# Four attention and MLP blocks on eight cores: all key tiles of a mix multiplied in one step instead of three

## Chip, cores and metric

The kernel runs on one Trainium2 chip, on its 8 cores. Each core computes one of the 8 batch elements, with no traffic between cores. The metric is the device time in microseconds of the slowest core.

## What is computed

The input of a core is x (256 by 512) and a context (256 by 512). It passes through four layers: l0, a cross attention over channels (head dimension 16, 512 queries and 512 keys); l1, an attention over rows (head dimension 32, 256 queries and keys) with an MLP; l2, an attention over channels (head dimension 64, 512 queries and keys), with a layer norm behind it; l3, a self attention (l3s), a cross attention (l3c) and an MLP. There are 16 heads everywhere, in float32. Cut to an attention and what follows it:

```python
attn = jnp.einsum('bhdi,bhdj->bhij', q, k) * scale
attn = jax.nn.softmax(attn, axis=-1)
out = jnp.einsum('bhij,bhdj->bhdi', attn, v).reshape(B_, Cq, Lq)
return _conv1x1(Wo, out) + bo[None, :, None] + query      # l0
...
hidden = out @ cproj_w + cproj_b + hidden_states           # l1
y = gelu(layer_norm(hidden, ln2_w, ln2_b) @ fc_w + fc_b) @ proj_w + proj_b
return hidden + y
```

## The kernel before

All steps of the program stand in one list, PLAN, and each engine walks it and issues what belongs to it; so within an engine the order is that of the list, and engines wait for each other by semaphores that count finished steps.

An attention block is cut into units. A unit is one bank of scores, 128 queries by 512 keys (or two times 128 by 256 in l1, l3s and l3c). l0 and l2 have 64 units each, the other blocks 16. A unit passes through these steps:

- score: TensorE multiplies q_stack and k_stack into one of three score banks (L1422, L1428, L1434). From the fourth unit on it waits until the exponential (or, with a mask, the maximum) of the unit three before is done.
- soft: VectorE takes the negative maximum of a row (L1120, in the masked blocks L1132), ScalarE the exponential into probs and its sum (L903). In the trace ScalarE's part is an ACTIVATE and a short read of the sum.
- turn: TensorE transposes probs by the identity in pieces of 128 by 128 (L1450), when the exponential is done.
- copy: the turned bank goes to SBUF as turned, by ScalarE (L913) or VectorE (L1142). KEPT_BY_DVE says which units VectorE takes: (4, 2) in l0 and l2, that is unit 2, 6, 10 and so on.
- mix: the turned pieces are multiplied with v (L1485), for a part of four units at a time. The keys lie in key tiles of 128, four in l0 and l2, two in the other blocks. In l0 one key tile of a part is four products of 128 by 32 weights and 128 columns, in four column groups of TensorE; in l2 it is two of 128 by 64 weights and 256 columns. A product of float32 has two records in the trace, so a mix "x8" in l0 is one key tile and "x16" two. In l0 two parts make a mix. Behind the last key tile of a mix, the inverse sums are transposed into the bank (L1491).
- sums, take, keep, keeplow: VectorE forms inverse sums (L1148, L1152); it scales the mixed bank (L1159, L1163); ScalarE rounds it (L929) and VectorE takes the rest (L1175), as the two parts of the later product.

units_plan (L137) puts these steps in order. Step number p of a block holds the score of unit p, and what is due then: the turn and copy of unit p - 3 (TURN_LAG, COPY_LAG), the mix of a part five steps after its last unit (MIX_LAG), and take, keep and keeplow 3, 4 and 5 steps later. Within a step the order is that of one list:

```python
ORDER = ["score", "turn", "mix", "copy", "sums", "take", "keep", "keeplow", "soft"]
...
        put(u, TURN_LAG, ("turn", st, u))
        put(u, COPY_LAG, ("copy", st, u))
```

So VectorE has the copy of unit p - 3 in its queue ahead of the maximum of unit p. Behind some steps of l2 stand inserts: the projections of the q, k and v of later chunks (L419 to L421, in products of three) and of the output. A chunk is 8 units of l2; its q and k go to DRAM and back into q_stack and k_stack by DMA (SyncE, L717, L722, L740). The steps due after the last unit of a block are put in a closing order of their own (`place`), in which the last two parts already stand with all their key tiles together.

GpSimd splits weights into two parts (L813, L818) throughout.

## Time and profile before

| | before |
|---|---|
| timed runs, us | 618.72, 630.92, 633.14 (median 630.92) |
| profiled execution, us | 618.69 |
| its span on the slowest core (core 4), us | 616.9 |
| spans of the eight cores, us | 609.6 to 616.9 |
| TensorE busy, share of the span | 549.2 us, 89% |
| VectorE busy | 375.6 us, 61% |
| ScalarE busy | 317.8 us, 52% |
| GpSimd busy | 313.2 us, 51% |
| mean granted TensorE clock, core 4 | 0.964 |

Around the span lie 1.8 us of the profiled execution's time. l0 runs from about 20 to 102 us, l1 from 124 to 160, its MLP to 226, l2 from 241 to 412, l3s from 449 to 490, l3c from 513 to 551, the last MLP to the end. Busy time is summed over overlapping records, and TensorE's records overlap, so the distance between the starts of two instructions tells more than the length of one. The granted clock is in shares of 2.4 GHz: 1.00 is that, 0.50 is 1.2 GHz.

### The profile page before, as it was taken

The page shows a single profiled execution, that of the slowest core. Times are in us where ns is not written, and L with a number is a line of the kernel's source. Part 1 is how long each engine was busy: PE and PEld are TensorE (multiplying, and loading weights), DVE is VectorE, ACT ScalarE, POOL GpSimd, SP SyncE. Part 2 cuts the span into 40 slices and gives each one's busy share as a digit, 9 for nine tenths or more (in the row PEclk, how much of TensorE's full clock was granted, in tenths as well). Part 3 has the DMA queues.
Part 4 walks back from the last instruction along what each step waited for, and adds up shares of the span by engine and source line. Part 5 has one row for each costly group of instructions (what it writes and reads, how often), then busy time and mean ns, then how long its engine had stood idle before and what let it go on. Part 6 is the DMA issues. An engine that isn't in the chain of part 4 may idle for free.

```text
span 616.9 us, 11636 instructions; the slowest of 8 cores (609.6 to 616.9 us)
## 1 busy us (share of the span) xinstructions
PE 549.2 (89%) x4102; PEld 437.0 (71%) x4102; DVE 375.6 (61%) x831; ACT 317.8 (52%) x800; POOL 313.2 (51%) x399
## 2 busy tenths in 40 slices
PE   4899999978888989999999999897898698778997
PEld 2676667865677779877787787565885497547975
DVE  5878885667554455566555555553569658966542
ACT  2699995476242224545535535542367636853221
POOL 5741001901549999886438455022203994114995
PEclk9999999978999999999999999899797899879999
DMA  8371400595045547865776666400048438702450
GB/s 233 119 176 28 125 1 3 141 227 197 1 84 172 171 141 229 266 202 165 198 202 181 189 178 175 132 2 1 18 138 247 147 103 215 230 1 69 141 167 34
DMA packets 38104, 84.00 MB, mean 136 GB/s; under 512 B 4256, under 2 KB 19232, under 8 KB 38048
## 3 DMA queue, kind: packets, MB, share of 16 engines
q1 hardware_dynamic: 38048, 83.28, 47.1%
q8 instruction: 33, 0.54, 0.4%
q14 instruction: 23, 0.19, 0.1%
HBM read 70.15 MB, written 13.11 MB: 135 GB/s over the span
## 4 chain that ended last, share of the span: by engine, by line
PE 61%; POOL 9%; DVE 9%; DMA 9%; issue 6%; ACT 4%; SPq 2%; POOLq 0%; ACTq 0%; DVEq 0%
POOL w_low L818 9%; PE in L419 9%; PE turn L1450 8%; PE in L420 8%; PE in L421 8%; PE mix L1485 8%; PE score L1434 5%; PE score L1422 3%; PE in L1485 3%; DMA w_raw<-in_weights 3%; PE in L1450 2%; SPq L711 2%; DMA q_stack<-scratch_q_l 1%; ACT probs L903 1%; DMA x_even<-in_x 1%
## 5 line engine op out<-in xcount | busy, mean ns | idle before, releaser
L818 POOL TENSOR_TENSOR w_low<-w_raw,w_high 128x256 fp32r<-128x256 f32 x336 | 252.0, 783 | 93.4 <-DVE w_high L1029 89.2
L813 POOL TENSOR_SCALAR w_high<-w_raw 128x1024 fp32r<-128x1024 f32 (+1 forms) x50 | 49.8, 996 | 194.5 <-PE in L421 129.0
L903 ACT ACTIVATE probs<-score,neg_max 128x512 f32<-128x512 f32 x128 | 88.8, 694 | 34.7 <-DVE neg_max L1120 33.5
L1450 PE MATMUL turn<-ident,probs 128*128 128x128 f32 x560 | 89.0, 284 | 9.2 <-ACT probs L903 8.8
L1450 PEld LDWEIGHTS turn<-ident,probs 128*128 128x128 f32 x560 | 71.0, 146 | 23.8 <-ACT probs L903 11.7
L1120 DVE TENSOR_REDUCE neg_max<-score 128x1 f32<-128x512 f32 x128 | 84.3, 681 | 3.1 <-PE score L1434 2.8
L913 ACT ACTIVATE turned<-turn 128x512 f32<-128x512 f32 x105 | 62.4, 594 | 39.1 <-PE turn L1450 39.0
L1485 PE MATMUL mix<-turned,v 128*32 128x128 f32 (+2 forms) x608 | 56.2, 348 | 3.6 <-issue 2.2
L903 ACT ACTIVATE probs<-probs,neg_max 128x256 f32<-128x256 f32 x96 | 47.8, 500 | 20.8 <-DVE neg_max L1132 20.8
L1434 PE MATMUL score<-k_stack,q_stack 128*128 128x512 f32 x128 | 44.8, 434 | 2.6 <-DMA q_stack<-scratch_q_l 2.6
L419 PE MATMUL in<-x_high,w_high 128*128 128x256 f32 (+1 forms) x132 | 38.9, 294 | 2.6 <-DVE x_low L1040 2.3
L1029 DVE CAST w_high<-w_raw 128x1024 fp32r<-128x1024 f32 x38 | 35.5, 948 | 6.7 <-DMA w_raw<-in_weights 6.6
L1142 DVE COPY turned<-turn 128x512 f32<-128x512 f32 x35 | 24.1, 690 | 25.3 <-PE turn L1450 25.1
L1132 DVE CUSTOM_DVE_ANT_0 probs<-score,mask_add 128x256 f32<-128x256 f32 x96 | 36.5, 421 | 2.8 <-PE score L1428 1.7
L420 PE MATMUL in<-x_low,w_high 128*128 128x256 f32 (+1 forms) x132 | 38.2, 290 | 0.0
L421 PE MATMUL in<-x_high,w_low 128*128 128x256 f32 (+1 forms) x132 | 38.1, 289 | 0.0
L419 PE MATMUL in<-c_high,w_high 128*128 128x256 f32 (+1 forms) x100 | 30.2, 302 | 8.2 <-DVE c_low L1035 7.5
L1078 DVE SCALAR_TENSOR_TENSOR chunk_parts<-in,cols,chunk_parts 128x256 fp32r<-128x256 f32 (+1 forms) x32 | 16.5, 547 | 33.8 <-ACT chunk_parts L873 33.8
L1485 PEld LDWEIGHTS mix<-turned,v 128*32 128x32 f32 (+1 forms) x608 | 23.0, 120 | 19.5 <-issue 14.6
L873 ACT ACTIVATE chunk_parts<-in,cols 128x256 fp32r<-128x256 f32 (+1 forms) x32 | 15.5, 522 | 38.3 <-PE in L421 20.8
L937 ACT ACTIVATE q_stack<-score,cols 128x256 fp32r<-128x256 f32 x24 | 11.4, 475 | 44.2 <-PE score L421 44.2
L1422 PE MATMUL score<-k_stack,q_stack 128*128 128x512 f32 x64 | 31.2, 489 | 2.5 <-ACT probs L903 1.2
(184 smaller groups left out, 1368.3 us busy)
## 6 DMA issues: line engine op xcount, KB each, us to landing
w_raw<-in_weights SPq DMA_DIRECT2D x82, 512.0 KB, 5.3
k_stack<-scratch_k_l SPq DMA_DIRECT2D x14, 512.0 KB, 8.1
scratch_k_l<-chunk_parts SPq DMA_DIRECT2D x8, 512.0 KB, 3.5
scratch_q_l<-chunk_parts SPq DMA_DIRECT2D x8, 512.0 KB, 3.8
q_stack<-scratch_q_l SPq DMA_DIRECT2D x14, 256.0 KB, 7.8
k_stack<-scratch_k_l SPq DMA_DIRECT2D x24, 128.0 KB, 4.8
k_stack<-scratch_k_l3c SPq DMA_DIRECT2D x16, 128.0 KB, 4.0
bias_row<-in_bias_rows SPq DMA_DIRECT2D x5, 256.0 KB, 7.0
```

The lines of the kernel that those rows point to most:

```text
L419: nc.tensor.matmul(out, lhs[0], rhs[0], start=start, stop=False)
L420: nc.tensor.matmul(out, lhs[0], rhs[1], start=False, stop=False)
L421: return nc.tensor.matmul(out, lhs[1], rhs[0], start=False, stop=stop)
L813: nc.gpsimd.tensor_scalar(high, src, 1.0, 1.0, ALU.mult, ALU.mult).then_inc(w_high, 1)
L818: ins = nc.gpsimd.tensor_tensor(low[:, at_part], src[:, at_part], raw(high)[:, at_part], ALU.subtract)
L903: ins = nc.scalar.activation(probs[:, u % PROB_SLOTS, e * st.keys:(e + 1) * st.keys], src[:, e * st.keys:(e + 1) * st.keys], ACT.Exp, scal ...
L913: nc.scalar.activation(turned[:, u % TURNED_SLOTS, :], turn_bank(st, i)[:, :], ACT.Copy).then_inc(kept_act, 1)
L1120: nc.vector.tensor_reduce(neg_max[:, u % MAX_SLOTS, 0:st.unit_tiles], s, AX.X, ALU.max, negate=True).then_inc(maxed, 1)
L1422: ins = nc.tensor.matmul(bank[:, :], q_stack[:, h % 2, a + tile * P:a + (tile + 1) * P], ks[:, a:a + COLS], start=True, stop=True)
L1434: ins = nc.tensor.matmul(bank[:, :], qs[:, b:b + P], ks[:, a:a + COLS], start=e == 0, stop=e == 1)
L1450: ins = nc.tensor.transpose(turn_bank(st, i)[:, a:a + P], probs[:, u % PROB_SLOTS, b:b + P], ident[:, :])
L1485: ins = nc.tensor.matmul(dst, v_sb[:, a:a + st.wide], moving, start=(part == 0 and j == 0), stop=(part == st.per_tile - 1 and j == st.key_ ...
```

## The change

The lag of a key tile's product no longer grows with its number. Before, key tile 0 of a part was put 5 steps after the part's last unit, tile 1 after 6 steps, tiles 2 and 3 after 7. Now all are put 5 steps after it.

```diff
         if u % st.part_units == st.part_units - 1:
             for j in range(st.key_tiles):
-                put(u, MIX_LAG + min(j, TAKE_LAG - 1), ("mix", st, u // st.part_units * st.key_tiles + j))
+                put(u, MIX_LAG, ("mix", st, u // st.part_units * st.key_tiles + j))
```

No instruction is added or removed. Only TensorE's order changes; those of VectorE, ScalarE, GpSimd and SyncE are the same row for row. Here "x4" counts products, not records of the trace.

TensorE's order in l0, from the first mix of the block on, before (a score row is one unit; "in" and "turn" in an L1450 row are the banks that turned pieces take):

```order
L1485 MATMUL in<-turned,v 32x128 x4
L1422 MATMUL score<-k_stack,q_stack 128x512
L1450 MATMUL turn<-ident,probs 128x128 x4
L1485 MATMUL in<-turned,v 32x128 x4
L1422 MATMUL score<-k_stack,q_stack 128x512
L1450 MATMUL in<-ident,probs 128x128 x4
L1485 MATMUL in<-turned,v 32x128 x8
L1422 MATMUL score<-k_stack,q_stack 128x512
L1450 MATMUL turn<-ident,probs 128x128 x4
L1422 MATMUL score<-k_stack,q_stack 128x512
L1450 MATMUL turn<-ident,probs 128x128 x4
L1485 MATMUL in<-turned,v 32x128 x4
```

The same place now:

```order
L1485 MATMUL in<-turned,v 32x128 x16
L1422 MATMUL score<-k_stack,q_stack 128x512
L1450 MATMUL turn<-ident,probs 128x128 x4
L1422 MATMUL score<-k_stack,q_stack 128x512
L1450 MATMUL in<-ident,probs 128x128 x4
L1422 MATMUL score<-k_stack,q_stack 128x512
L1450 MATMUL turn<-ident,probs 128x128 x4
L1422 MATMUL score<-k_stack,q_stack 128x512
L1450 MATMUL turn<-ident,probs 128x128 x4
L1485 MATMUL in<-turned,v 32x128 x16
```

The second and third mix rows moved up into the first, which has 16 products. Between two mixes stand four scores and four turns with nothing else among them.

TensorE's order in l2, at the last part in front of a round without inserts, before (64x256 is a product of 64 weight columns and 256 moving ones; L1491 transposes inverse sums):

```order
L1485 MATMUL mix<-turned,v 64x256 x2
L1434 MATMUL score<-k_stack,q_stack 128x512 x2
L1450 MATMUL turn<-ident,probs 128x128 x4
L1485 MATMUL mix<-turned,v 64x256 x4
L1491 MATMUL mix<-ident,inv_wide 128x128 x2
L1434 MATMUL score<-k_stack,q_stack 128x512 x2
L1450 MATMUL turn<-ident,probs 128x128 x4
L1434 MATMUL score<-k_stack,q_stack 128x512 x2
L1450 MATMUL turn<-ident,probs 128x128 x4
L1485 MATMUL mix<-turned,v 64x256 x2
L1434 MATMUL score<-k_stack,q_stack 128x512 x2
```

The round behind it now:

```order
L1485 MATMUL mix<-turned,v 64x256 x8
L1491 MATMUL mix<-ident,inv_wide 128x128 x2
L1434 MATMUL score<-k_stack,q_stack 128x512 x2
L1450 MATMUL turn<-ident,probs 128x128 x4
L1434 MATMUL score<-k_stack,q_stack 128x512 x2
L1450 MATMUL turn<-ident,probs 128x128 x4
L1434 MATMUL score<-k_stack,q_stack 128x512 x2
L1450 MATMUL turn<-ident,probs 128x128 x4
L1434 MATMUL score<-k_stack,q_stack 128x512 x2
L1450 MATMUL turn<-ident,probs 128x128 x4
L1485 MATMUL mix<-turned,v 64x256 x8
```

The mix has 8 products at one place, with L1491 right behind it, where it had 2, 2 and 4 in three steps.

VectorE's order in l0, which is the same before and now, around the copy of a turned unit:

```order
L1120 TENSOR_REDUCE neg_max<-score 128x1 x2
L1142 COPY turned<-turn 128x512
L1175 TENSOR_TENSOR mixed_low<-in,mixed_high 128x128
L1120 TENSOR_REDUCE neg_max<-score 128x1
L1148 RECIPROCAL inv_sum<-row_sum 128x8
```

The two maxima on top are of the steps ahead; the copy (L1142), the low part (L1175) and then the maximum of the step's own unit stand in this order.

## Rows read from the trace of the kernel before

**Rows 1.** Stretches: stretch, length; busy us (records) by engine; PEclk, DMA share, GB/s.
```profile
31.00:101.00 70.00, 69.11 (x818) 48.31 (x817) 54.77 (x114) 63.97 (x169) 9.20 (x10) 1.00 0.31 72
145.00:149.00 4.00, 3.39 (x31) 1.99 (x32) 3.51 (x14) 2.81 (x10) 2.15 (x4) 1.00 0.41 122
149.00:153.00 4.00, 1.64 (x11) 0.97 (x10) 3.67 (x15) 3.75 (x14) 0.00 (x0) 0.98 0.29 117
153.00:157.00 4.00, 3.90 (x26) 2.06 (x26) 2.44 (x9) 1.95 (x7) 0.00 (x0) 0.59 0.00 0
```

**Rows 2.** Order of time in l0: start us, length us, engine, line, out<-in, records.
```profile
87.53 0.43 PE L1485 MATMUL in<-turned,v 128*32 128x128 f32 x8
...
87.89 0.50 PE L1422 MATMUL score<-k_stack,q_stack 128*128 128x512 f32 x1
...
88.22 0.60 PE L1450 MATMUL turn<-ident,probs 128*128 128x128 f32 x4
...
88.86 0.69 DVE L1142 COPY turned<-turn 128x512 f32<-128x512 f32 x1 [0.75 <-PE turn L1450]
...
89.47 0.28 DVE L1175 TENSOR_TENSOR mixed_low<-mix,mixed_high 128x128 fp32r<-128x128 f32 x1
89.66 0.68 DVE L1120 TENSOR_REDUCE neg_max<-score 128x1 f32<-128x512 f32 x1
...
89.97 0.65 PE L1485 MATMUL in<-turned,v 128*32 128x128 f32 x16
...
90.38 0.69 ACT L903 ACTIVATE probs<-score,neg_max 128x512 f32<-128x512 f32 x1 [0.41 <-DVE neg_max L1120]
...
90.55 0.50 PE L1422 MATMUL score<-k_stack,q_stack 128*128 128x512 f32 x1
...
90.88 0.60 PE L1450 MATMUL turn<-ident,probs 128*128 128x128 f32 x4
...
91.24 0.48 PE L1422 MATMUL score<-k_stack,q_stack 128*128 128x512 f32 x1
```

**Rows 3.** Order of time in l2, columns as in rows 2.
```profile
380.81 0.60 PE L1450 MATMUL turn<-ident,probs 128*128 128x128 f32 x4
...
382.25 0.65 PE L1485 MATMUL mix<-turned,v 128*64 128x256 f32 x4
...
383.40 0.60 PE L1450 MATMUL turn<-ident,probs 128*128 128x128 f32 x4
...
383.93 0.65 PE L1485 MATMUL mix<-turned,v 128*64 128x256 f32 x4
384.04 0.69 DVE L1142 COPY turned<-turn 128x512 f32<-128x512 f32 x1 [1.41 <-PE turn L1450]
...
384.51 0.73 PE L1434 MATMUL score<-k_stack,q_stack 128*128 128x512 f32 x2
384.65 0.41 DVE L1175 TENSOR_TENSOR mixed_low<-mixed,mixed_high 128x256 fp32r<-128x256 f32 x1
...
384.98 0.68 DVE L1120 TENSOR_REDUCE neg_max<-score 128x1 f32<-128x512 f32 x1
...
385.61 1.08 PE L1485 MATMUL mix<-turned,v 128*64 128x256 f32 x8
385.70 0.69 ACT L903 ACTIVATE probs<-score,neg_max 128x512 f32<-128x512 f32 x1 [1.39 <-DVE neg_max L1120]
...
386.63 0.44 PE L1491 MATMUL mix<-ident,inv_wide 128*128 128x128 f32 x2
...
387.37 0.60 PE L1450 MATMUL turn<-ident,probs 128*128 128x128 f32 x4
...
390.57 0.73 PE L1434 MATMUL score<-k_stack,q_stack 128*128 128x512 f32 x2 [2.60 <-DMA q_stack<-scratch_q_l]
...
391.67 1.06 PE L1485 MATMUL mix<-turned,v 128*64 128x256 f32 x4
...
398.34 0.60 PE L1450 MATMUL turn<-ident,probs 128*128 128x128 f32 x4
```

## The prediction

> **What bounds the kernel now.** I read the stretches first. In block l0 (31 to 101 us) TensorE is busy for 69.11 of 70 us and ScalarE for 63.97, all at full clock [rows 1]. Then I read the instructions in order of time, since a change of order is priced by the distance between starts and not by busy time. In l0, TensorE's starts follow each other without a wait, so its order sets the pace; the same holds in l2. In the short blocks (l1, l3s, l3c) it waits for exponentials and its busy share drops to 1.64 of 4 us [rows 1].
>
> Starts give these prices on TensorE in l0 [rows 2]. From a mix of 8 records (4 products, two records each) to the next score 0.36 us (87.53 to 87.89); from one of 16 records 0.58 (89.97 to 90.55), so 8 records more cost 0.22 and a fixed 0.14 is paid at each visit. Score to turn 0.33 (90.55 to 90.88), turn to score 0.36 (90.88 to 91.24), but turn to mix 0.53 (383.40 to 383.93 in l2 [rows 3]; the same distance holds in l0). So a visit to the mix costs 0.14 + 0.17 = 0.31 us beside its products. Four units of l0 are now 4 score-to-turns, 3 turn-to-mixes, 1 turn-to-score and mixes of 8, 8 and 16 records: 1.32 + 1.59 + 0.36 + 0.36 + 0.36 + 0.58 = 4.57 us.
>
> **Which loop stands behind it.** Call a unit by its number modulo 4. VectorE copies the turned unit 2 (KEPT_BY_DVE is (4, 2) in l0 and l2), and in the plan that copy stands ahead of the maximum of unit 1 of the next four ("copy" before "soft"), which VectorE takes in order. The rows show the whole chain without a gap between links [rows 2]: turn of unit 2 at 88.22, VectorE's copy 88.86 (0.64), its low part 89.47 (0.61), its maximum 89.66 (0.19), ScalarE's exponential 90.38 (0.72), and the score that needs this exponential's bank three units later at 91.24 (0.86). That is 3.02 us; without the low part, which comes every eighth unit, 2.83. TensorE today spends just as long there: 0.53 + 0.36 + 0.33 + 0.53 + 0.58 + 0.33 + 0.36 = 3.02 us, three quarters of the mix among it. The chain is hidden with nothing to spare.
>
> **What the change does.** It adds and removes no instruction. The mix of a part moves whole to the step of its first key tile, step 0 modulo 4, between the turn of unit 1 and the score of unit 1; the two visits at steps 1 and 2 go. VectorE's, ScalarE's, GpSimd's and SyncE's orders, with every DMA issue, stay as they are; 14 parts of l0, 14 of l2 and 2 of each short block move (the last two of a block already stood whole in its closing order). The waits of the first tile (copies kept, bank free) are at the same place as before. The one wait that comes two steps earlier, for the inverse sums, costs nothing: they are formed in the step of the last unit's turn, two steps ahead of the new place.
>
> On TensorE alone that saves per part 2 x (0.53 - 0.36) = 0.34, and the mixes shrink from 0.36 + 0.36 + 0.58 = 1.30 to 0.58 + 2 x 0.22 = 1.02, so 0.62 us: four units would take 3.95. But the 3.02 us between the turn of unit 2 and the score lose their two visits: 3 x 0.36 + 2 x 0.33 = 1.74 us remain against a chain of 2.83 or 3.02, since the chain starts only after the burst. Everything queued on TensorE behind that score (turn, burst, next score and turn) waits with it.
>
> *l0.* The new loop is chain 2.83 + score to turn 0.33 + turn to mix 0.53 + burst 1.02 + score to turn 0.33 = 5.04, with 0.19 more every second time: 5.13 against 4.57, or +0.56 for four units. ScalarE, with 63.97 of 70 us, has room for that. Thirteen such rounds: +7.3. The first burst adds 1.02 - 0.36 = 0.66 at once and the last stretch gives about 0.2 back: **l0 +7.7**. Bounds: -6.0 if ScalarE were all that is left (70 - 63.97), +9 if the low part stood in every round.
>
> *l2.* A mix of 4 records costs 0.58 (383.93 to 384.51), of 8 records 1.02 (385.61 to 386.63), so the burst of 16 is estimated from these at 1.90 [rows 3]. On TensorE the saving is 0.34 + (0.58 + 0.58 + 1.02 - 1.90) = 0.62, of 6.56 us for four units (380.81 to 387.37). The chain is 0.64 (383.40 to 384.04) + 0.61 + 0.33 + 0.72 (to 385.70) + 0.86 (taken from l0) = 3.16. From a score that waited to the mix behind it is 1.10 (390.57 to 391.67), from the weight transposes behind a burst to the turn of unit 2 0.74 (386.63 to 387.37). Loop: 3.16 + 1.10 + 1.90 + 0.74 = 6.90, or +0.34. This holds only where nothing else stands between that turn and that score. In nine of the thirteen rounds projections of the next chunks (24 or more products) are inserted there, and they cover the 1.1 us that the chain lacks: 9 x -0.62 = -5.6. Four rounds have none (they begin with the bursts at steps 16, 32, 48 and 52): 4 x 0.34 = +1.4, of which the last two, 0.7, vanish in the wait for q_stack that follows them (2.60 us before unit 56 [rows 3]). The burst that comes first adds 1.90 - 0.58 + 0.19 = 1.5, the last stretch gives 1.2 back. Sum -5.6 + 0.7 + 1.5 - 1.2 = **l2 -4.6**. If the cover is gone, the nine are worth nothing or +0.34 each; bounds -8.7 (14 x 0.62) to +4.
>
> *l1, l3s, l3c.* Six parts. Saved visits are hidden where TensorE waits anyway (149 to 153 us [rows 1]), and a longer burst delays a score by what was saved: taken as **0**, since the row nearest to it shows the engine mostly idle; bounds 6 x 0.62 = -3.7 and +3.7.
>
> Sum +7.7 - 4.6 + 0 = +3.1 on the profiled execution's 618.7 us: **621.8**. That execution agrees with the lowest of the three timed runs, 618.72; their median is 630.92, since the two others lie 12 to 14 us higher. If the changed kernel is timed in such company its median moves up alike, and I keep room for that in the range.
>
> **Rivals.** *Only TensorE counts* (0.07). If VectorE's copy did not hold the maximum back, the savings stand everywhere: l0 -6.0 (ScalarE's room), l2 -8.7 with 1.5 given back to the q_stack wait, short blocks -3.7, in all -17.4: 601. For it speaks 69.11 of 70 us busy; against it the chain's rows, whose links touch. The Trainium skill, TensorEngine Tiling, Key Properties, says that changing the tiling mode drains the engine; by that rule alone, fewer changes mean this outcome. The 0.17 us of turn to mix agrees with it.
>
> *The stalls cost the clock* (0.16), the case on the other side. The new l0 loop leaves TensorE idle for 1.1 of 5.1 us. The clock did fall after a stretch with 1.64 of 4 us busy (149 to 153, then 0.59 granted), and stayed at 1.00 through one with 3.39 of 4 (145 to 149) [rows 1]. No row shows a stretch like the new loop. A fall's price: from mix 391.67 to turn 398.34, 6.67 us, against 5.12 for the same steps at full clock (382.25 to 387.37) [rows 3]: 1.55 us. It decides from the sixth fall on, (12.4 - 3.1) / 1.55; with one in each of 17 stalled rounds, 621.8 + 26 = 648. The Trainium skill's page TensorE: Matmul & The Clock Gate, in its section on psum-queue depth-cycling, tells of a kernel whose frequent short idle times between groups made the clock swing; that rule would give this outcome, and no row of before bears on it at this idle share.
>
> *The cover fails* (0.15). The chunk copies that VectorE and ScalarE make for the inserted projections lie in the same queues and could stretch the chain; then l2 gives +1.0 and the sum is 627.4. Against it: the inserts are longer than the lack.
>
> *The chain gives way in part* (0.07): a link shortens when engines are less loaded; l0 +2, sum about 616.
>
> **How the numbers follow.** The forecast has 0.55 and its own range 616 to 628, from l0 5 to 9, l2 -6 to -2, short blocks within 2. Leaving out the first rival and the far end of the second gives 612 to 636. Measurement can tell about 2%, 12 us. Faster takes the first rival, 0.07. Slower takes the clock with six falls or more (0.15) and the ends of the cover rival (0.04): 0.19. Same 0.74.
>
> **What would show it.** In l0, four units at 5.0 to 5.2 us; a wait of about 1.1 us of TensorE's score for ScalarE's probs in every fourth unit; VectorE's copy of unit 2 starting 0.64 after the turn behind each burst, and ScalarE idle before unit 1's exponential; a burst of 32 records at about 1.0 us. In l2, rounds with projections at 5.9 plus these, the four others at 6.9. Wrong would be: no such wait (then the chain is not a loop), or a granted clock below 1.00 inside l0 (then the second rival).

## The result and the profile after

| | before | after |
|---|---|---|
| timed, us: median (lowest to highest), runs | 624.82 (617.14 to 633.14), 4 | 627.80 (623.41 to 635.25), 4 |
| profiled execution, us | 618.69 | 629.18 |
| span of the slowest core (core 4 both times), us | 616.9 | 627.4 |
| spans of the eight cores, mean, us | 612.7 | 620.7 |
| TensorE busy, share of the span | 549.2, 89% | 539.4, 86% |

After over before is 1.0143, with a 95% interval from 1.0095 to 1.0191. The ratio is of the fast executions alone, without two before (630.92 and 633.14) and one after (635.25), while the medians in the table are of all and differ by 0.5% only. The forecast was 622 us, a range of 616 to 628, and no change that can be told (+0.5% on the profiled execution's time). The profiled execution took 629.18 us, and the kernel became slower by 1.4%: less than the 2% that the prediction took as the least that can be told, but well outside the interval of no change.

To see where the time went I cut every core's TensorE rows into blocks: from a block's first score to its last one, and from there to the last transposes of inverse sums (its tail). Means over the eight cores, in us:

| | before | after | after minus before | forecast |
|---|---|---|---|---|
| l0, first to last score + tail | 75.4 + 5.5 | 81.9 + 6.7 | **+7.7** | +7.7 |
| l2, the same | 163.6 + 7.8 | 161.1 + 9.5 | **-0.9** | -4.6 |
| up to l0's first score | 19.5 | 20.4 | +0.9 | 0 |
| l1, l3s, l3c with tails and the ways between | 340.8 | 341.1 | +0.3 | 0 |
| mean span | 612.7 | 620.7 | +7.9 | +3.1 |

(The rows are rounded means, so they add up to 8.0.) The 0.9 ahead of l0's first score lies before anything that the change touches; in the later kernels it started at 19.1 to 19.8 us, whichever order they have. Core 4, the slowest, gained 10.5: 7.6 in l0, -0.3 in l2, 2.9 in l3s, 0.3 in all the rest. l3s on that core is not a place where the change took much from the others (28.5 to 29.5 and a tail of 11.0 to 12.9, against means of 27.5 to 27.7 and 11.7 to 11.7), so about 2.6 of the 10.5 is how core 4 fell out in that execution.

On the page, VectorE now has 16% of the chain that ended last, where it had 9%, and TensorE 51% for 61%:

```profile
PE 51%; DVE 16%; POOL 9%; issue 9%; DMA 7%; ACT 5%; SPq 2%; POOLq 0%; ACTq 0%; DVEq 0%
```

**l0.** The stretch of [rows 1], and a shorter one, of the kernel after (columns as there):

```profile
31.00:101.00 70.00, 60.02 (x731) 45.70 (x729) 49.12 (x104) 59.02 (x159) 9.35 (x11) 1.00 0.31 73
60.00:80.00 20.00, 17.02 (x207) 12.77 (x206) 14.86 (x32) 16.64 (x46) 0.00 (x0) 1.00 0.38 107
```

TensorE is busy for 60.02 of 70 us where it was busy for 69.11, and the granted clock is 1.00 as before. What it waits for, in the view of waits from 31 to 110 us (us in total, times, longest):

```profile
PE score L1422 <- ACT probs L903: 9.8, 16, 0.8
PE mix L1485 <- ACT turned L913: 0.7, 1, 0.7
```

Thirteen of the sixteen waits for probs are long ones, 0.63 to 0.76 us, one in each round. Before, no wait of a score for probs stood in that view. In order of time, one round, which answers to [rows 2]:

```profile
68.34 1.08 PE L1485 MATMUL mix<-turned,v 128*32 128x128 f32 x32
...
69.75 0.60 PE L1450 MATMUL in<-ident,probs 128*128 128x128 f32 x4
...
70.39 0.69 DVE L1142 COPY turned<-in 128x512 f32<-128x512 f32 x1 [1.61 <-PE in L1450]
...
71.00 1.28 DVE L1120 TENSOR_REDUCE neg_max<-score 128x1 f32<-128x512 f32 x2
...
71.71 0.69 ACT L903 ACTIVATE probs<-score,neg_max 128x512 f32<-128x512 f32 x1 [0.82 <-DVE neg_max L1120]
...
72.54 0.50 PE L1422 MATMUL score<-k_stack,q_stack 128*128 128x512 f32 x1 [0.67 <-ACT probs L903]
...
73.41 1.08 PE L1485 MATMUL in<-turned,v 128*32 128x128 f32 x32
```

These rows have the chain of the prediction link by link: burst at 68.34, turn of unit 2 at 69.75, copy at 70.39 (0.64), maximum at 71.00 (0.61), exponential at 71.71 (0.71), score at 72.54 (0.83), next burst at 73.41. The round takes 5.07 us, the next one, with the low part in it, 5.20; the forecast was 5.04 and 5.23. From the turn of unit 2 to the score it is 2.79 us, where TensorE's own steps would take 1.74. All thirteen rounds together take 67.1 us on this core (32.13 to 99.22), where they took 60.1 (31.98 to 92.08): +7.0, and the other 0.6 to 0.7 lies at the two ends of the block.

**l2.** I took the time from the start of one part's first mix to that of the next, each round named by the step at which it begins. Most rounds are alike on all eight cores to 0.03 us; where they are not, the mean over the cores and the range stand here:

| rounds of l2 (four units) | before | after | change each | forecast each |
|---|---|---|---|---|
| 7 with projections of a later chunk, no output's product | 9.34, 12.22, 15.02 | 8.66, 11.54, 14.33 | -0.69 | -0.62 |
| 2 that also have the output's product (steps 24, 40) | 12.12 | 12.39 (11.89 to 12.78), 12.56 (11.83 to 13.02) | +0.27, +0.44 | -0.62 |
| 2 without inserts (steps 16, 32) | 6.55 | 7.28 (6.97 to 7.93), 7.25 (6.89 to 7.99) | +0.73, +0.69 | +0.34 |
| 2 without inserts, q_stack behind them (48, 52) | 6.55, 8.33 (7.55 to 9.79) | 7.22 (6.88 to 7.72), 8.10 (6.91 to 10.40) | +0.67, -0.23 | 0 together |
| last part: mix of step 60 to the last transposes (core 0) | 12.41 | 13.41 | +1.0 | +0.3 (1.5 - 1.2) |

A round without inserts on core 4, burst to burst in 6.89 us as the chain has it (6.90), which answers to the turns and mixes of [rows 3]:

```profile
380.39 1.95 PE L1485 MATMUL mix<-turned,v 128*64 128x256 f32 x16
382.27 0.44 PE L1491 MATMUL mix<-ident,inv_wide 128*128 128x128 f32 x2
...
386.14 0.73 PE L1434 MATMUL score<-k_stack,q_stack 128*128 128x512 f32 x2 [0.72 <-ACT probs L903]
...
387.28 1.95 PE L1485 MATMUL mix<-turned,v 128*64 128x256 f32 x16
```

Two of the seven rounds had longer times on some cores (13.15 for 11.53 on core 7 once, where the granted clock was 0.50 from 297.8 to 301 us, and over 10.3 on two cores behind the q_stack wait), so on the mean core the seven gave 4.4 together, not 4.8.

The times of the rounds of steps 16, 32 and 48 (without inserts) and of those with the output's product differ from core to core by up to 1.2 us, where before they were alike to 0.01. What differs is how long two of VectorE's steps take: the low part (L1175), 0.41 us in [rows 3], and the spreading of the inverse sums (L1152), 0.29. Core 3 in the round of step 32:

```profile
340.11 1.06 POOL L813 TENSOR_SCALAR w_high<-w_raw 128x1024 fp32r<-128x1024 f32 x1 [2.25 <-DMA w_raw<-in_weights]
340.17 1.27 DVE L1175 TENSOR_TENSOR mixed_low<-mixed,mixed_high 128x256 fp32r<-128x256 f32 x1
...
342.90 0.73 PE L1434 MATMUL score<-k_stack,q_stack 128*128 128x512 f32 x2 [1.58 <-ACT probs L903]
```

GpSimd had just begun to split weights, and VectorE's low part took 1.27 us instead of 0.41; the score waited 1.58 us where core 4 above waits 0.72, and the round took 7.99 us instead of 6.89. Over the eight cores, the low parts of l2 that run beside no GpSimd step take 0.41 to 0.43 us, before (94 of them) and after (81); of those beside one, 22 of 34 and 30 of 47 take longer, up to 1.28. L1152 goes the same way, 0.29 to 0.30 alone and up to 1.18 beside GpSimd. In the 24 rounds of steps 16, 32 and 48 on the eight cores, a round takes 6.89 us, what its low part takes beyond 0.42, and up to 0.7 more where L1152 is stretched. Before, VectorE's stretched steps cost nothing: these rounds were at 6.55 and 12.12 on every core. In l0 all cores agree, and there GpSimd is busy for 9.35 of 70 us, where it is for 71.87 of 130 in l2 (270 to 400, core 4).

VectorE's queue in the round of step 24, core 0 of the kernel after:

```profile
309.66 0.69 DVE L1142 COPY turned<-turn 128x512 f32<-128x512 f32 x1 [1.93 <-PE turn L1450]
...
310.14 3.04 POOL L818 TENSOR_TENSOR w_low<-w_raw,w_high 128x256 fp32r<-128x256 f32 x4
310.27 0.88 DVE L1175 TENSOR_TENSOR mixed_low<-mixed,mixed_high 128x256 fp32r<-128x256 f32 x1
...
311.08 0.68 DVE L1120 TENSOR_REDUCE neg_max<-score 128x1 f32<-128x512 f32 x1
311.41 0.47 PE L419 MATMUL in<-mixed_high,w_high 128*128 128x512 f32 x1
...
311.88 0.71 DVE L1152 COPY inv_wide<-inv_sum 128x256 f32<-128x256 f32 x1
...
313.89 0.68 DVE L1120 TENSOR_REDUCE neg_max<-score 128x1 f32<-128x512 f32 x1
...
314.49 1.40 DVE L1193 SCALAR_TENSOR_TENSOR x_even<-in,cols,x_odd 128x512 f32<-128x512 f32 x2
...
315.28 0.39 PE L419 MATMUL in<-w_high,c_high 128*128 128x256 f32 x1 [0.88 <-DVE x_even L1193]
```

And the same place of the kernel before (core 4):

```profile
308.12 0.48 PE L419 MATMUL in<-mixed_high,w_high 128*128 128x512 f32 x1
...
309.79 0.75 DVE L1193 SCALAR_TENSOR_TENSOR x_even<-in,cols,x_odd 128x512 f32<-128x512 f32 x1 [0.82 <-PE in L421]
...
310.97 0.28 PE L419 MATMUL in<-w_high,c_high 128*128 128x256 f32 x1
...
311.17 0.75 DVE L1193 SCALAR_TENSOR_TENSOR x_even<-in,cols,x_odd 128x512 f32<-128x512 f32 x1 [0.63 <-PE in L421]
```

Before, VectorE stood idle and took the first half of the output 1.67 us after its product began. Now it is 3.08 us behind (311.41 to 314.49): its copy of the turned unit came late, behind the burst, the steps queued after the copy stand ahead of the take, and two of them are stretched beside GpSimd (0.88 for 0.41, 0.71 for 0.29). The next projection needs the bank and waits 0.88. Where neither is stretched, as on core 7, this round takes 11.89 us, and that of step 40 takes 11.83 on core 1.

The last part of l2, on core 0 of the kernel after, has two waits more; before, the one wait of this kind was 0.3 us:

```profile
409.31 0.63 PE L1450 MATMUL turn<-ident,probs 128*128 128x128 f32 x4 [1.31 <-ACT turned L913]
...
410.46 0.63 PE L1450 MATMUL turn<-ident,probs 128*128 128x128 f32 x4 [0.53 <-ACT turned L913]
```

### The profile page after: what moved, and what is told of

It is laid out like the page before. It is cut to its first block, busy times and chain, and to the rows that moved or that the text cites. A ratio compares the mean times of both kernels' runs of the same rounds, so it can differ in the third digit from the quotient of the medians.

```text
span 627.4 us, 11636 instructions; the slowest of 8 cores (617.4 to 627.4 us)
## 1 busy us (share of the span) xinstructions
PE 539.4 (86%) x4102; PEld 441.9 (70%) x4102; DVE 374.0 (60%) x831; ACT 316.1 (50%) x800; POOL 313.2 (50%) x399
## 4 chain that ended last, share of the span: by engine, by line
PE 51%; DVE 16%; POOL 9%; issue 9%; DMA 7%; ACT 5%; SPq 2%; POOLq 0%; ACTq 0%; DVEq 0%
POOL w_low L818 9%; PE in L419 8%; PE in L420 7%; PE in L421 7%; PE mix L1485 7%; PE turn L1450 6%; PE score L1434 4%; DVE neg_max L1120 3%; PE in L1485 2%; DMA w_raw<-in_weights 2%; DVE score L1129 2%; ACT probs L903 2%; DVE probs L1132 2%; PE score L1422 2%; SPq L711 1%
## 5 line engine op out<-in xcount | busy, mean ns | idle before, releaser
L1450 PE MATMUL turn<-ident,probs 128*128 128x128 f32 x560 | 89.6, 285 | 14.2 <-ACT probs L903 12.2
L1450 PEld LDWEIGHTS turn<-ident,probs 128*128 128x128 f32 x560 | 70.9, 146 | 30.2 <-ACT probs L903 18.4
L1142 DVE COPY turned<-turn 128x512 f32<-128x512 f32 x35 | 24.1, 690 | 51.0 <-PE turn L1450 49.9
L1485 PE MATMUL mix<-turned,v 128*32 128x128 f32 (+2 forms) x608 | 49.7, 359 | 4.3 <-issue 2.2
L1485 PEld LDWEIGHTS mix<-turned,v 128*32 128x32 f32 (+1 forms) x608 | 27.4, 126 | 19.3 <-issue 8.6
L1428 PE MATMUL score<-k_stack,q_stack 128*128 128x256 f32 x96 | 23.9, 336 | 11.4 <-DMA q_stack<-scratch_q_l 3.7
```

The costliest lines, as they stand in the source:

```text
L1450: ins = nc.tensor.transpose(turn_bank(st, i)[:, a:a + P], probs[:, u % PROB_SLOTS, b:b + P], ident[:, :])
L1485: ins = nc.tensor.matmul(dst, v_sb[:, a:a + st.wide], moving, start=(part == 0 and j == 0), stop=(part == st.per_tile - 1 and j == st.key_ ...
```

## The experiments

Each kernel is set against the kernel before. Where a diff has only the line of the mixes, the old line is that of the kernel before, with `min(j, TAKE_LAG - 1)`. Block times are means over eight cores, as above, "first to last score + tail".

**1. The change in l0 alone.**

```diff
-                put(u, MIX_LAG, ("mix", ...))
+                put(u, MIX_LAG + (0 if st is L0 else min(j, TAKE_LAG - 1)), ("mix", ...))
```

> The key tiles stand together in l0 alone; l2 and the short blocks keep the order of before. Theory A (in each four units of l0 the burst pushes back the turn of unit 2, whose copy stands ahead of the next maximum on VectorE, and the chain of 2.83 to 3.02 us behind it is no longer covered): first to last score of l0 rises from 75.4 to 81.9 us and the block's tail by 1.2, so 7.7 us more than before, ratio about 1.012. Rival B (the loss of the changed kernel lies in all blocks alike, as a cost of the long visit to the mix): only the share of l0, some 14 of 34 moved parts, so about 3.5 us more.

Measured: 1.0093 (1.0062 to 1.0124); l0 81.8 + 6.7, l2 163.5 + 7.8. All of l0's loss is there without the rest.

**2. The change in l2 alone.**

```diff
-                put(u, MIX_LAG, ("mix", ...))
+                put(u, MIX_LAG + (0 if st is L2 else min(j, TAKE_LAG - 1)), ("mix", ...))
```

> The key tiles stand together in l2 alone. Theory A: in l2 most rounds are covered by projections and gain 0.7 us each; the rounds with the output's product and those without inserts lose it again, so the block is 0 to 2 us shorter than before (first to last score 161 against 163.6, tail 9.5 against 7.8) and the total within 2 us of before. Rival B (loss in all blocks alike): 3.5 us more than before.

Measured: 0.9956 (0.9930 to 0.9982); l0 75.5 + 5.5, l2 160.6 + 9.7. The gain of l2 is small, -1.1 us on the mean core, and again partly eaten by its tail.

**3. The whole mix one step later, in l0 and l2.** The burst then stands behind the turn of unit 2, whose copy VectorE makes while it runs.

```diff
-                put(u, MIX_LAG, ("mix", ...))
+                put(u, MIX_LAG + (1 if st in (L0, L2) else 0), ("mix", ...))
```

> All key tiles together, but in l0 and l2 one step later (6 steps behind the part's last unit), so that the burst stands behind the turn of unit 2 instead of ahead of it; the short blocks as in the changed kernel. Theory A: VectorE's copy and the chain now run under the burst. Between that turn and the score in question TensorE works 0.53 + 1.02 + 0.33 + 0.36 + 0.33 + 0.36 = 2.93 us against a chain of 2.83 to 3.02, so no stall is left; l0 goes from 4.57 us for four units to ScalarE's own 4.3, first to last score 71 to 72 us; l2 gains about 0.65 in nearly every round, first to last score 155 to 158. Total 8 to 12 us under before, 606 to 610. Rival B (a burst of 1.0 or 1.9 us starves ScalarE wherever it stands): l0 stays at 5.1 us for four units, the total at that of the changed kernel, 626.

Measured: **0.9872 (0.9842 to 0.9903)**, faster than the kernel before. l0 74.3 + 5.6, l2 155.0 + 8.1. In l2 the rounds with inserts lose 0.69 us each (but the last on three cores, where it takes 9.49 to 9.72 at half the clock), the two with the output's product 0.70 (11.42 for 12.12), and three of those without 0.70 (5.85 for 6.55, on one core 5.97 once); the fourth, in front of the wait for q_stack, is at 8.45 for 8.33. VectorE's low parts are stretched here too (up to 1.00 us), and it costs nothing again. In l0 the gain is smaller than expected. The stretch 35 to 85 of this kernel:

```profile
35.00:85.00 50.00, 46.99 (x573) 36.35 (x577) 42.04 (x88) 47.24 (x127) 7.24 (x7) 1.00 0.34 90
```

ScalarE is now the fullest engine, with 47.24 of 50 us. From 60 us on, rounds of 4.28 or 4.29 us take turns with rounds of 4.69 to 4.71 (core 0). Experiments 9 to 11 follow that up.

**4. The changed kernel with the chain cut another way:** in l0 and l2 VectorE's maximum is queued ahead of its copy; TensorE's order is as after the change.

```diff
+def max_first(plan):
+    out, held = [], []
+    for kind, st, i in plan:
+        if kind == "copy" and st in (L0, L2) and i + COPY_LAG < st.units:
+            held.append((kind, st, i))
+            continue
+        out.append((kind, st, i))
+        if kind == "soft" and held:
+            out += held
+            held = []
+    return out
...
-                for kind, st, i in PLAN:
+                for kind, st, i in max_first(PLAN):
```

> The changed kernel, but in l0 and l2 VectorE takes the maximum of the step's own unit ahead of its copy of the turned unit instead of behind it. TensorE's order is that of the changed kernel. Theory A: the chain behind the turn of unit 2 is cut; what is left begins at the score of unit 1 (about 0.5 to its maximum, 0.72 to the exponential, 0.86 to the score that waits, 2.1 us) against 0.33 + 1.74 = 2.07 us of TensorE's work, so the wait of 0.65 us falls to 0.1 or less; l0 first to last score 71 to 74 us, l2 155 to 159 with the wait for x_even behind the output's product shorter; total 606 to 612. Rival B (the burst itself): as the changed kernel, 626. Rival C (the copy of unit 2 now comes too late for a bank): TensorE's turn waits for VectorE's turned.

Measured: 0.9899 (0.9870 to 0.9928); l0 75.2 + 5.8, l2 158.1 + 8.6. The burst is as long and as early as in the changed kernel; only two steps of VectorE's queue changed places, and 6.7 us of l0 and 3.0 of l2 came back. So it is the chain, not the burst by itself, that costs. The same holds for the two rounds with the output's product: they take 11.45 and 11.55 us on the mean core (12.39 and 12.56 in the changed kernel), and of their projections one on one core still waits for x_even, 0.21 us. The rounds of steps 16, 32 and 48 are at 6.15, 6.45 and 6.18.

**5. l2 alone, with the two rounds that have the output's product left as before.**

```diff
-                put(u, MIX_LAG, ("mix", ...))
+                put(u, MIX_LAG + (0 if st is L2 and u + MIX_LAG not in (24, 40) else min(j, TAKE_LAG - 1)), ("mix", ...))
```

> As l2_only, but the parts that open the two rounds of l2 with the output's product (bursts at steps 24 and 40) keep the three steps of before. Theory D (in these rounds the chain holds VectorE's queue back by the burst, so its two x_even additions of the output come later than TensorE has the next projection ready, and TensorE waits 0.8 us for the bank, 1.1 with what it refills): these rounds go from 12.5 back to the 12.1 us of before, first to last score of l2 from 160.6 to about 160, the wait for x_even goes. Rival E (the wait has to do with the output's product itself having moved up against the mixed bank): wait for x_even stays at 0.8 us.

Measured: 0.9974 (0.9962 to 0.9986); l2 158.8 + 10.6. The two rounds take 12.12 to 12.13 us on every core, against 12.39 and 12.56 in the changed kernel and 12.65 and 12.41 on the mean core of experiment 2. The waits of TensorE in l2 on core 0 of this kernel:

```profile
PE score L1434 <- ACT probs L903: 3.3, 4, 1.1
PE turn L1450 <- ACT turned L913: 1.8, 2, 1.3
PE mix L1485 <- DVE mixed L1163: 1.1, 3, 0.7
PE in L419 <- DVE mixed_low L1175: 1.0, 1, 1.0
PE in L1529 <- DVE x_even L1201: 0.9, 1, 0.9
```

No projection waits for x_even any more, on any core; the wait that is left (L1529) is of the layer norm behind the block. The gain of the block is 1.8 against experiment 2, of which its tail takes 0.9 again. Only 0.8 of the 1.8 is in the two rounds; the rest fell in rounds that the edit leaves alone (steps 32, 52 and 56), and why the tail grew stays open. The whole is not faster than experiment 2: the two intervals overlap.

**6. The changed kernel, but for the last part ahead of the closing order in l0 and l2.**

```diff
-                put(u, MIX_LAG, ("mix", ...))
+                put(u, MIX_LAG + (0 if u + MIX_LAG != st.units - 4 or st not in (L0, L2) else min(j, TAKE_LAG - 1)), ("mix", ...))
```

> As the changed kernel, but in l0 and l2 the last part ahead of the closing order (burst at step 60) keeps the three steps of before. Theory F (in the closing order the last turns of l2 wait 1.31 and 0.53 us for ScalarE's copies, which are late since the last burst held up their turns; the loss at the block's end comes from that burst): l2's end, last mix of step 60 to last transposes, goes back from 13.4 to 12.4 us, l0's tail and last scores lose about 0.7, total 1.5 us under the changed kernel. Rival G (the closing order is late because all rounds are): the waits of 1.31 and 0.53 stay.

Measured: 1.0098 (1.0063 to 1.0133); l0 82.4 + 5.5, l2 160.9 + 7.8. Both tails are those of the kernel before. The wait that was 1.31 and 0.53 on core 0 is now

```profile
PE turn L1450 <- ACT turned L913: 0.3, 1, 0.3
```

The last part of l2 takes 12.41 us again. So the tails' +1.2 and +1.7 are the price of that one part, though 0.5 of l0's reappears ahead of the last score.

**7. The kernel before with VectorE's two steps swapped** (the function of experiment 4).

```diff
-                for kind, st, i in PLAN:
+                for kind, st, i in max_first(PLAN):
```

> The order of before on TensorE, with VectorE's maximum ahead of its copy in l0 and l2 as in the run named swap. Theory A: before, the chain of 2.83 to 3.02 us was covered by 3.02 us of TensorE's work, so cutting it frees nothing: l0 first to last score 75.4 and l2 163.6, both within 0.5 us, total within 2 us of before. Rival H (the swap itself is what gained in that run, not the end of the stall): 5 us or more under before.

Measured: 1.0020 (0.9998 to 1.0042); l0 75.7 + 5.3, l2 163.5 + 7.8. The swap by itself brings nothing. The 1.0% of experiment 4 comes only with the burst: the visits saved pay as soon as the chain is out of the way.

**8. Experiments 3 and 4 together.**

```diff
-                put(u, MIX_LAG, ("mix", ...))
+                put(u, MIX_LAG + (1 if st in (L0, L2) else 0), ("mix", ...))
...
-                for kind, st, i in PLAN:
+                for kind, st, i in max_first(PLAN):
```

> All key tiles together one step later in l0 and l2, with VectorE's maximum ahead of its copy. Theory A: no chain is uncovered in either part alone, so the two do not add up; l0 is held by ScalarE at 73.5 to 75 us, l2 stays at 155 us, total 608 to 611. If in the run named late a part of the chain (3.02 against 2.93 us in every second round) still held l0 back, l0 falls by up to 1 us.

Measured: 0.9904 (0.9887 to 0.9920); l0 75.9 + 5.6, l2 155.6 + 8.1. The two ways to cut one chain do not add up, and l0 is 1.6 us slower than in experiment 3, where 73.5 to 75 was expected. Every second round of l0 now takes 5.11 us; why stays open.

In experiments 9 to 11 the three kernels were granted 0.87 to 0.89 of the clock in l2 (250 to 400 us), where it was 0.98 to 1.00 otherwise. The kernel before, run beside them, took 639.03 us in the median at a mean clock of 0.91, for 0.96 to 0.97 beside the others. The ratios are to these runs, but of the blocks only l0 is compared here, where the clock was 1.00 as ever.

**9. The changed kernel, with VectorE copying unit 1 of every four instead of unit 2, in l0 and l2.** The turn of unit 1 stands ahead of the burst.

```diff
-KEPT_BY_DVE = {"l0": (4, 2), "l1": (2, 0), "l2": (4, 2), ...}
+KEPT_BY_DVE = {"l0": (4, 1), "l1": (2, 0), "l2": (4, 1), ...}
```

> The changed kernel, with one thing else: in l0 and l2 VectorE copies the turned unit 1 of every four instead of unit 2 (ScalarE takes unit 2). Theory A (the chain turn of unit 2, VectorE's copy, maximum of unit 1, exponential, score costs l0 its 7.7 us): the turn of unit 1 stands ahead of the burst, so its copy is made while the burst runs, and the maximum is queued behind nothing that starts after the burst. First-to-last score in l0 falls from 81.9 to 74 to 76 us, l2 from 161.1 to 155 to 159, total about 612. Rival (what costs is the burst of 32 products as such, which keeps scores back from ScalarE, whoever copies what): l0 stays at 80 to 82, total about 622.

Measured: 0.9887 (0.9845 to 0.9929); l0 **72.4** + 6.1, better than expected and the lowest so far. One round in order of time, core 0:

```profile
66.15 0.60 PE L1450 MATMUL in<-ident,probs 128*128 128x128 f32 x4
66.68 1.08 PE L1485 MATMUL in<-turned,v 128*32 128x128 f32 x32
66.78 0.62 ACT L913 ACTIVATE turned<-turn 128x512 f32<-128x512 f32 x1
66.79 0.69 DVE L1142 COPY turned<-in 128x512 f32<-128x512 f32 x1 [0.30 <-PE in L1450]
67.26 0.72 ACT L903 ACTIVATE probs<-score,neg_max 128x512 f32<-128x512 f32 x1
...
68.11 0.70 ACT L903 ACTIVATE probs<-score,neg_max 128x512 f32<-128x512 f32 x1
...
69.44 0.69 ACT L903 ACTIVATE probs<-score,neg_max 128x512 f32<-128x512 f32 x1
...
70.59 0.69 ACT L903 ACTIVATE probs<-score,neg_max 128x512 f32<-128x512 f32 x1
...
71.14 1.08 PE L1485 MATMUL in<-turned,v 128*32 128x128 f32 x32
```

The copy starts 0.11 us after the burst does, and runs beside it. The round takes 4.46 us, most others in this block 4.28 to 4.35. ScalarE is idle for 0.04 us at most between its steps here: its exponentials are 0.85 us apart (67.26 to 68.11) where VectorE makes the copy, and 1.15 (69.44 to 70.59) where ScalarE makes one itself. Four units so take it 3 x 1.15 + 0.85 = 4.30. A rounding of the mixed bank (L929) comes on top in some rounds: in the one shown it stands between 67.26 and 68.11, and the next distance is 1.33; in others the round stays at 4.35.

**10. Experiment 3 with eight copies more on ScalarE in l0.**

```diff
-KEPT_BY_DVE = {"l0": (4, 2), ...}
+KEPT_BY_DVE = {"l0": (8, 2), ...}
```

> The variant in which the whole mix stands one step later in l0 and l2, and in l0 VectorE copies one turned unit in eight instead of one in four, so ScalarE has 8 copies more. A copy lengthens the distance between two of ScalarE's exponentials by about 0.48 us (1.14 with one between, 0.66 without). Theory G (with the chain cut, l0 is held by ScalarE's own work, 47.24 of 50 us busy): first-to-last score in l0 rises from 74.3 by 3 to 4 us to 77.3 to 78.3, all else as it was. Rival (TensorE's own order is what is left in l0, ScalarE only follows): 74 to 75.

Measured: 0.9886 (0.9790 to 0.9982), the widest interval of all; l0 74.9 + 5.6. Expected was +3 to +4 us in l0 if ScalarE's work set the pace there, and it is +0.6. The price was too high: by the distances of experiment 9 a copy is worth 0.30 us, not 0.48, which makes 2.4 for eight. And the eight copies went to every second round. On core 0 the short rounds of experiment 3, 4.28 us, are as they were; the long ones went from 4.70 to 4.79. The short ones are at ScalarE's own time (4.30), with nothing idle between its exponentials. The long ones were not: their distances add up as 1.30 + 1.11 + 1.16 + 1.14 = 4.71, with 0.29 us idle in the second, and four copies and a rounding now fill that (4 x 1.15 and some 0.2). So by these rows ScalarE set the pace of experiment 3 in every second round only. In the same stretch it is now busy for 49.13 of 50 us.

**11. Experiment 3 with VectorE copying one unit in three in l0.**

```diff
-KEPT_BY_DVE = {"l0": (4, 2), ...}
+KEPT_BY_DVE = {"l0": (3, 2), ...}
```

> The variant in which the whole mix stands one step later in l0 and l2, and in l0 VectorE copies one turned unit in three instead of one in four, so ScalarE has 5 copies fewer and VectorE 5 more (42.04 of 50 us busy before that). Theory G (ScalarE's own work holds l0): first-to-last score in l0 falls from 74.3 by 5 x 0.48 = 2.4 us to about 72. Rival 1 (TensorE's order is what is left): 74 to 75. Rival 2 (a copy of VectorE that falls between a burst's turns and a maximum makes the chain again wherever unit 2 modulo 4 or its like is VectorE's): l0 rises, 75 to 78.

Measured: 0.9980 (0.9939 to 1.0022); l0 77.3 + 6.4. Taking work off ScalarE made l0 3 us slower. The place of the copy decides here, and not the number of copies:

```profile
68.01 0.69 DVE L1142 COPY turned<-turn 128x512 f32<-128x512 f32 x1 [1.36 <-PE turn L1450]
...
69.33 0.69 ACT L903 ACTIVATE probs<-score,neg_max 128x512 f32<-128x512 f32 x1 [0.76 <-DVE neg_max L1120]
...
70.16 0.50 PE L1422 MATMUL score<-k_stack,q_stack 128*128 128x512 f32 x1 [0.59 <-ACT probs L903]
```

Here the copy is of a unit whose turn stands behind the burst again, and the chain of the changed kernel is back, link by link.

**12. The best of each block:** l0 as in experiment 9, l2 as in experiment 3.

```diff
-KEPT_BY_DVE = {"l0": (4, 2), ...}
+KEPT_BY_DVE = {"l0": (4, 1), ...}
...
-                put(u, MIX_LAG, ("mix", ...))
+                put(u, MIX_LAG + (1 if st is L2 else 0), ("mix", ...))
```

> In l0 the mix whole in its first step, as in the changed kernel, with VectorE copying the turned unit 1 of every four instead of unit 2; in l2 the mix whole one step later, with VectorE's copy as before; short blocks as in the changed kernel. If the two gains stand side by side: first-to-last score in l0 72.4 (3.0 below the kernel before), in l2, at full clock, 155.0 (8.6 below), its tail 8.1, so a mean span some 11 to 12 us under the kernel before and a ratio of 0.980 to 0.984. Rival (what is gained in l0 is lost in the last part of l0 and in the way to the next block): ratio about 0.987, as with the mix one step later in both.

Measured: 0.9870 (0.9831 to 0.9910); l0 72.2 + 6.1, l2 156.2 + 8.1. l0's gain of 2.6 us (tail included) stands; l2 is 1.2 above experiment 3, nearly all of it in the round of step 52 with the wait for q_stack (9.53 us on the mean core, 7.64 to 11.83, against 8.45, 7.00 to 9.19); the rounds ahead of it are the same to 0.03 us on six cores. The mean span is 602.8, 9.9 below the kernel before's 612.7, but the slowest core is at 606.9, and the ratio is that of experiment 3, not the 0.980 to 0.984 of the theory. Two intervals that overlap so far don't say which of the two kernels is the faster; both beat the kernel before and the changed one.

## Why the prediction was wrong

**The chain in l0 was right, mechanism and size.** Forecast +7.7, measured +7.7, with rounds of 5.07 and 5.20 us, a score's wait in every fourth unit and the copy 0.64 behind the turn. The wait is 0.7 us in the trace where 1.1 was given: 1.1 is the distance by starts (2.79 less 1.74), and the idle time is counted from the modelled end of a turn. That the sum met to 0.1 is partly luck: the thirteen rounds gave 7.0 for a forecast 7.3, and the ends 0.7 for 0.5. Experiment 1 has it alone; experiments 4 and 9 take the chain away in two ways while the burst stays, and the loss is gone.

**The step that failed is the sum of l2, "-4.6".** It measured -0.9. Of the 4.8 us between the forecast (+3.1) and the mean core (+7.9) this is 3.7. Taken by its terms:

- "They cover the 1.1 us that the chain lacks: 9 x -0.62 = -5.6." For seven of the nine rounds this holds (4.4 us gained for 4.3). For the two with the output's product it does not: forecast -1.2, measured +0.7 in all, a miss of 1.9. The inserts cover TensorE's lack, but this product is handed to VectorE inside the round, and VectorE's queue is the one that the burst holds back. I had asked only which engine is covered, not what the late queue must still deliver within the cover. Where no step of VectorE is stretched, such a round still takes 11.83 or 11.89 and not 11.50, which is 0.7 of the 1.9; the other 1.2 is steps stretched beside GpSimd. Experiment 4 shows the queue to be the cause: with the same burst, and VectorE's maximum ahead of its copy, the rounds fall to 11.45 and 11.55. Experiment 5 shows that it is the burst of these two parts that brings it: without it they are at 12.12 or 12.13 on every core again.
- "Four rounds have none: 4 x 0.34, the last two vanish": forecast +0.7, measured +1.9, a miss of 1.2. The loop of 6.90 has the low part at the 0.33 of [rows 3], where it runs alone. The best of these rounds are at 6.88 or 6.89, where the chain puts them, but in others GpSimd stretches the low part or L1152, and the range over the cores is 6.88 to 7.99. Against 6.89 this adds 0.39, 0.36 and 0.33 on the mean core in the rounds of steps 16, 32 and 48. Of the two in front of q_stack, 0.4 in all did not vanish.
- "The burst that comes first adds 1.5, the last stretch gives 1.2 back": forecast +0.3, measured +1.0 (12.41 to 13.41). The closing order takes the last turns, and they wait for ScalarE's copy, which is late from the burst ahead of it. Experiment 6 shows it: with that part as before, the tail is 7.8 again.

Together 1.9 + 1.2 + 0.7, less the 0.1 that the seven rounds did better: the miss of 3.7. Some 2.3 of it is VectorE's steps stretched beside GpSimd (1.2 in the rounds with the output's product, 1.1 in the others), an estimate from the distance to the rounds without a stretch; no run takes GpSimd's work away. The prediction took VectorE's links from rows where it ran alone and had no term for this. What makes the stretches cost is the burst: the kernel before and experiment 3 have them too, and their rounds are alike on all cores. The rest of the first term and the third share an oversight: a burst delays a queue, and I followed this delay to one consumer (the score) and not to the others (the bank of the output, the copies of the closing order).

The rival "the cover fails" had the right place and the wrong mechanism: the chunk copies did not stretch the chain, and most rounds stayed covered. Its price, l2 +1.0, is nearer to what was measured than the forecast's, and the 0.15 that I gave it too little.

**The clock did not fall in l0.** The rival on the slower side had a fall of the clock in each stalled round, and l0 was granted 1.00 throughout on every core, with TensorE busy for 17.02 of 20 us and a wait of 0.63 to 0.76 us in every round. The Trainium skill's page TensorE: Matmul & The Clock Gate, section on psum-queue depth-cycling, has the clock swing under frequent short idle times between groups of products; in these rows it does not. The loss in l0 came from the chain, not from the clock. In l2 the rival may have come about once: on core 7, TensorE's score waited 1.53 us behind a stretched low part, and in the next round the clock was at half for 3.4 us; that round took 13.15 us for 11.53, which is near the rival's price (1.62 for 1.55). On cores 3 and 5 waits of 1.58 and 1.50 us of the same kind brought no fall, so the cause of this one stays open. Cores 4 and 5 had a fall about the wait for q_stack (below). No other core of the changed kernel had one within l2.

**"Only TensorE counts" had the right saving in it.** Its price of 0.62 us for a round of l2 measured 0.69, and with the chain cut (experiment 3) it holds in all rounds there but those about the wait for q_stack: 163.6 to 155.0, where this rival had -8.7, with 1.5 given back to that wait. (Its own terms add up to -16.9 and 602 us, not -17.4 and 601.) By the Trainium skill, TensorEngine Tiling (Array Packing), Key Properties, a change of tiling mode drains the engine, and fewer changes are then a gain; the trace agrees in that two visits less give 0.69 us a round in l2, though it does not part the drain from what else a visit costs. In l0 the bound of -6.0 was too large: it was ScalarE's busy sum, and it reached -3.2 (experiment 12). ScalarE's own starts, 3 x 1.15 + 0.85 and the rounding, already take 4.3 to 4.5 of the 4.6 us that four units took before (32.40 to 92.58 on core 0, thirteen rounds).

**Short blocks** were forecast at 0 and measured +0.3 together with the ways between them. The rest of the difference, 0.9 ahead of l0 on the mean core and some 2.6 on core 4 beyond the mean, is no work of the change that I can point to; the profiled time has it all the same, and a forecast for a slowest core of eight should leave room for it.

## What to carry to other kernels

Gathering small products into one burst saves TensorE a visit each, but it moves everything behind the burst by its length: look for the instruction that another engine can only start behind the burst, and for what stands behind that one in its in-order queue. If it lies there, move the burst by one step or give that instruction to a unit on the burst's other side; here that turned +1.4% into -1.3%. When inserted work covers a wait on one engine, list what the delayed queue must deliver within the cover, and look at the end of the loop by itself, where nothing follows to hide a delay. And when a queue that had slack comes to set the pace, price its steps by their longest lengths in the trace too, with the other engines at work, and not by one row where it ran alone.

## What the runs showed of the hardware beyond what was expected

VectorE's low part (L1175, 0.41 us alone) and its spreading of the inverse sums (L1152, 0.29 alone) take up to 1.28 and 1.18 us beside a step of GpSimd, while its maximum, which reads a score bank, stays at 0.67 to 0.69 us beside GpSimd too.

Where ScalarE is idle by a sum, it may be full by its starts: in experiment 9 two exponentials stand 0.85 us apart with a record of 0.70 and a read of the sum, and 1.15 us with a copy of 0.60 between, and it is busy for 48.24 to 49.15 of 50 us over the cores (stretch 35 to 85).

And about the q_stack wait on core 4 of the changed kernel, 3.38 us, the granted clock went to half (0.50 from 395.0 to 401.7 us), as it did after the one of 2.60 us before [rows 3]:

```profile
395.68 1.22 PE L1434 MATMUL score<-k_stack,q_stack 128*128 128x512 f32 x2 [3.38 <-DMA q_stack<-scratch_q_l]
396.69 1.05 PE L1450 MATMUL turn<-ident,probs 128*128 128x128 f32 x4
397.68 3.68 PE L1485 MATMUL mix<-turned,v 128*64 128x256 f32 x16
401.29 0.66 PE L1491 MATMUL mix<-ident,inv_wide 128*128 128x128 f32 x2
```

From the burst to the transposes 3.61 us, where it is 1.88 at full clock: a gathered burst that falls into such a stretch pays 1.7 us at once. The round that this burst opens, of step 56, took 10.57 us on this core against 8.62 on core 0; the one ahead of it, with the wait, took 10.40 against 7.48.
